# Adding the row beta to the residual input: VectorE in the projection stage, or GpSimd in the routed block

### Which function is being tuned?

```python
# x: (8, 1024, 256) f32, 16 heads of 16
q, k, v = heads(x @ Wq.T + bq), heads(x @ Wk.T + bk), heads(x @ Wv.T + bv)
sim = q @ k.T / sqrt(16) / (abs(temperature) + 0.1)
w = sigmoid(sum_f alpha[f] * sin(2 pi sim / freq[f] + phi[f])); w = w / (w.sum(-1) + 1e-10)
out = heads_back(w @ v) @ Wo.T + bo
attn = (out - mean(out)) / sqrt(var(out) + 1e-5) * gamma + beta
x1 = layernorm(x + attn)               # the residual: x + beta is formed here
y = layernorm(x1 + ffn(x1))            # ffn: 127 routed tokens of each batch pass an attention block
                                       # and an MLP, the rest of them is passed through
```

### Which lines change?

The row beta is loaded in the projection stage. VectorE adds it in place to x once TensorE has turned that batch, SyncE's queue stores the sum to a new scratch array xb_d (1 MB a batch), and the next load of that x buffer is issued behind that store, after v's. VectorE's loop over batches 1 to 7 is written out. The routed block fetches xb_d, laid out by partition, in place of x; its load of beta, GpSimd's add and VectorE's wait for it are gone.

```diff
 project_qkv
+    sp.dma_start(beta_row[:], beta.partition_broadcast(P)).then_inc(b_loaded, 16)
-    def keep(b, split=False):
+    def keep(b, k, more, split=False):
+        sp.wait_ge(x_added, b + 1)
+        sp.dma_start(xb_d[b, :, :, :], x_in[:, k, :, :]).then_inc(x_kept, 16)
         ...                                   # stores of q, v, for b = 0 of the split q
+        if more:
+            sp.wait_ge(x_kept, 16 * (b + 1))
+            load(b + 2, k)
         ...                                   # store of k
-    for each b: sp.wait_ge(x_turned, b + 2); load(b + 2, k); keep(b)
+    for each b: keep(b, k, b < B - 2)
+    sp.wait_ge(x_kept, 16 * B)
     def body(b, split):                       # VectorE
+        dve.wait_ge(x_turned, b + 2)
+        nc.vector.tensor_tensor(x_in[:, b % 2, :, :], x_in[:, b % 2, :, :],
+                                beta_row[:].unsqueeze(1).broadcast_to([P, LT, D]), ALU.add).then_inc(x_added, 1)
         dve.wait_ge(q_summed, b + 1)
-    body(0, True)
-    with dve.Fori(1, B, 1) as b:
-        body(b, False)
+    for b in range(B):
+        body(b, b == 0)
 routed_block
-    for n, v in enumerate((bo, gamma, beta, router_w.rearrange("d o -> (d o)"), ln1, ln2)):
+    for n, v in ((0, bo), (1, gamma), (3, router_w.rearrange("d o -> (d o)")), (4, ln1), (5, ln2)):
-    sp.dma_start(x_in[:], x[n, :, :].rearrange("(t p) d -> p t d", p=P)).then_inc(S["in_loaded"], 16)
+    sp.dma_start(x_in[:], xb_d[n, :, :, :]).then_inc(S["in_loaded"], 16)
-    pool.wait_ge(S["in_loaded"], 112 * front + 112)
-    nc.gpsimd.tensor_tensor(x_in[:], x_in[:], rows[:, 2, :].unsqueeze(1).broadcast_to([P, LT, D]),
-                            ALU.add).then_inc(S["xb_ready"], 1)
-    ready_f("xb_ready")                       # VectorE, before L1229
-CONST_LOADS = 16
+CONST_LOADS = 15
```

More of the change, by code:

```diff
@@ L74, in wait_pos, with project_qkv @@
         eng.wait_ge(sem, value)
-def project_qkv(nc, x, wq, bq, wk, bk, wv, bv, temperature, alpha, phi, q_d, qs_d, k_d, v_d, vs_d, tab_d):
+def project_qkv(nc, x, wq, bq, wk, bk, wv, bv, temperature, alpha, phi, beta, q_d, qs_d, k_d, v_d, vs_d, xb_d, tab_d):
     with ExitStack() as ctx:
@@ L85, in project_qkv @@
         bias = sb("p_bias", [P, 3, KC])
-        bv_row = sb("p_bv_row", [P, D])
+        bv_row, beta_row = sb("p_bv_row", [P, D]), sb("p_beta_row", [P, D])
         temp = sb("p_temp", [P, 5])
@@ L111, in project_qkv @@
         tab_in, tab_step, tab_done, tab_kept, rate_in = sem("tab_in"), sem("tab_step"), sem("tab_done"), sem("tab_kept"), sem("rate_in")
+        x_added, x_kept = sem("x_added"), sem("x_kept")
         totals, tot_ready, tot_kept = sem("totals"), sem("tot_ready"), sem("tot_kept")
@@ L158, in _ @@
                 for b in range(2):
-                    sp.wait_ge(x_turned, b + 2)
-                    load(b + 2, b)
-                    keep(b, b == 0)
+                    keep(b, b, True, b == 0)
                 with sp.Fori(1, B // 2 - 1, 1) as pair:
                     for k in range(2):
[L165 to L169, removed]
+                        keep(2 * pair + k, k, True)
+                keep(B - 2, 0, False)
+                keep(B - 1, 1, False)
                 sp.wait_ge(tot_ready, 1)
@@ L281, in _ @@
                 tabs.close()
-                dve.wait_ge(b_loaded, 80)
+                dve.wait_ge(b_loaded, 96)
                 nc.vector.scalar_tensor_tensor(temp[:, 1:2], temp[:, 0:1], -1.0, temp[:, 0:1], ALU.mult,
@@ L312, in body @@
                 def body(b, split):
+                    dve.wait_ge(x_turned, b + 2)
+                    nc.vector.tensor_tensor(x_in[:, b % 2, :, :], x_in[:, b % 2, :, :], beta_row[:].unsqueeze(1).broadcast_to([P, LT, D]),
+                                            ALU.add).then_inc(x_added, 1)
                     dve.wait_ge(q_summed, b + 1)
@@ L356, in _ @@
                 act.sem_inc(k_ready, 1)
-                act.wait_ge(b_loaded, 80)
+                act.wait_ge(b_loaded, 96)
                 with act.Fori(0, B, 1) as b:
@@ L711, in _, with routed_block @@
                 heads_by_batch(dve, body)
-def routed_block(nc, x, o_d, vs_d, wo_a, bo, gamma, beta, mask, positions, router_w, router_b, wq, wk, wv, wo, w1, w2,
+def routed_block(nc, xb_d, o_d, vs_d, wo_a, bo, gamma, mask, positions, router_w, router_b, wq, wk, wv, wo, w1, w2,
                  ln1, ln2, y_out):
@@ L783, in routed_block @@
                  "att_drawn mixed ms2 dev4 normed2 h2_turned h2_drawn up gelu_ready down var5 dev5 "
-                 "res_ready dense_stored scattered thr_ready xb_ready out_row_ready").split()
+                 "res_ready dense_stored scattered thr_ready  out_row_ready").split()
         S = {n: sem("r_" + n) for n in names}
@@ L878, in body @@
                     passed = 0 if back is None else 3 * back + 1
-                    if front is not None:
-                        pool.wait_ge(S["in_loaded"], 112 * front + 112)
-                        nc.gpsimd.tensor_tensor(x_in[:], x_in[:], rows[:, 2, :].unsqueeze(1).broadcast_to([P, LT, D]),
-                                                ALU.add).then_inc(S["xb_ready"], 1)
                     if back is not None:
@@ L1339, in build @@
     f = lambda n: t[f"L0_ffn_{n}"]
-    tab_d = scratch("tab_d", [H, 4, NF])
+    tab_d, xb_d = scratch("tab_d", [H, 4, NF]), scratch("xb_d", [B, P, LT, D])
     project_qkv(nc, a("x"), a("Wq"), a("bq"), a("Wk"), a("bk"), a("Wv"), a("bv"), a("temperature"),
-                a("alpha"), a("phi"), q_d, qs_d, k_d, v_d, vs_d, tab_d)
+                a("alpha"), a("phi"), a("beta"), q_d, qs_d, k_d, v_d, vs_d, xb_d, tab_d)
     oscillatory_attention(nc, tab_d, q_d, qs_d, k_d, v_d, ph_d, o_d)
-    routed_block(nc, a("x"), o_d, vs_d, a("Wo"), a("bo"), a("gamma"), a("beta"), f("attention_mask"), f("position_ids"),
+    routed_block(nc, xb_d, o_d, vs_d, a("Wo"), a("bo"), a("gamma"), f("attention_mask"), f("position_ids"),
                  f("router_w"), f("router_b"), f("wq"), f("wk"), f("wv"), f("wo"), f("w1"), f("w2"), f("ln1"), f("ln2"), out)
```

### What does the profiler show before the change?

The page is one execution under the profiler, slowest core; times in us unless marked ns, Lnnn a source line. Parts: engine busy times, 40 slices in busy tenths (PEclk is TensorE's granted clock), DMA queues, the critical chain, the costliest instruction groups (busy, mean ns, idle before and its releaser), DMA issues. The chain is left out here.

```text
span 6887.9 us, 128540 instructions
## 1 busy us (share of the span) xinstructions
PE 6057.8 (88%) x48057; PEld 4345.6 (63%) x48057; DVE 5879.6 (85%) x4549; ACT 5853.6 (85%) x5874; POOL 147.9 (2%) x217
## 2 busy tenths in 40 slices
PE   7499999999999999999999999999999999935555
PEld 4366666666666666666666666666666666625444
DVE  5299889988999889988998899889988888858886
ACT  1199999999999999999999999999999999911222
POOL 0000000000000000000000000000000000011000
PEclk8799999999999999999999999999999999966677
DMA  7422112221222112211221122112211111122220
GB/s 267 161 69 80 56 48 66 78 63 47 63 76 69 48 55 79 72 46 50 82 77 47 47 80 78 47 49 74 79 54 47 46 45 48 37 72 54 55 58 21
DMA packets 469580, 463.10 MB, mean 67 GB/s; under 512 B 163636, under 2 KB 351956, under 8 KB 467864
## 3 DMA queue, kind: packets, MB, share of 16 engines
q1 hardware_dynamic: 463512, 448.56, 21.5%
q0 software_dynamic: 5376, 5.30, 0.3%
HBM read 291.45 MB, written 162.14 MB: 66 GB/s over the span
## 5 line engine op out<-in xcount | busy, mean ns | idle before, releaser
L659 ACT ACTIVATE a_wave<-a_ps_turn 128x1024 f32<-128x1024 f32 x5120 | 4903.7, 1356 | 66.0 <-PE a_ps_turn L593 65.7
L593 PE MATMUL a_ps_turn<-a_q_r,a_k_r 64*128 64x512 f32 x20480 | 3384.8, 397 | 358.7 <-ACT a_wave L659 280.2
L676 DVE SCALAR_TENSOR_TENSOR a_weight<-a_wave,a_head_c,a_weight 128x2048 f32<-128x2048 f32 x1536 | 3613.2, 2352 | 81.3 <-DVE a_weight L676 0.5
L593 PE MATMUL a_ps_turn<-a_q_r,a_rounder 64*128 64x512 f32 x20480 | 3237.2, 391 | 4.3 <-issue 4.3
L593 PEld LDWEIGHTS a_ps_turn<-a_q_r,a_k_r 64*128 64x128 f32 x20480 | 1951.7, 184 | 1510.6 <-ACT a_wave L659 828.8
L593 PEld LDWEIGHTS a_ps_turn<-a_q_r,a_rounder 64*128 64x128 f32 x20480 | 1978.5, 185 | 240.6 <-issue 8.9
L676 DVE SCALAR_TENSOR_TENSOR a_weight<-a_wave,a_head_c 128x2048 f32<-128x2048 f32 x512 | 1203.5, 2351 | 559.5 <-ACT a_wave L659 559.5
L653 ACT ACTIVATE a_weight<-a_weight,a_head_c 128x2048 f32<-128x2048 f32 x512 | 1178.5, 2302 | 36.6 <-issue 31.4
L613 PE MATMUL a_ps_out<-a_weight,a_v_r 128*32 128x512 f32 x4096 | 546.4, 605 | 8.4 <-ACT a_weight L653 6.8
L613 PEld LDWEIGHTS a_ps_out<-a_weight,a_v_r 128*32 128x32 f32 x4096 | 80.6, 108 | 195.1 <-issue 184.4
L572 POOL COPY a_head_c<-a_table 128x5 f32 (+1 forms) x128 | 56.8, 444 | 5619.2 <-ACT a_weight L653 5619.2
(11 more groups left out here) (234 smaller groups left out, 2093.9 us busy)
## 6 DMA issues: line engine op xcount, KB each, us to landing
a_q_r<-qs_d SPq DMA_DIRECT2D x256, 320.0 KB
qs_d<-a_q_hl SPq DMA_DIRECT2D x224, 320.0 KB, 5.3
a_k_r<-k_d SPq DMA_DIRECT2D x512, 128.0 KB
a_q_r<-qs_d SPq DMA_DIRECT2D x256, 160.0 KB
k_d<-p_k_hl SPq DMA_DIRECT2D x8, 4096.0 KB, 12.8
a_k_r<-k_d SPq DMA_DIRECT2D x512, 64.0 KB
o_d<-a_out SPq DMA_DIRECT2D x512, 34.0 KB
num<-o_d SPq DMA_DIRECT2D x32, 512.0 KB
```

The lines of the kernel that those rows point to most:

```text
L593: last = nc.tensor.matmul(ps_turn[slot_of(r, s, f)][:, half, :], exact(w(rows[half])), exact(q_r[rows[half], k, f, :]), start=(i == 0), st ...
L659: nc.scalar.activation(wave[:, s // 2 % 2, f, s % 2, :], ps_turn[slot_of(r, s, f)][:].rearrange("p a b -> p (a b)"), ACT.Sin, scale=TURN_I ...
L676: return v.scalar_tensor_tensor(both(weight[:, i, :, :]), both(wave[:, i % 2, f, :, :]), head_c[:, k, f:f + 1], to, ALU.mult, ALU.add)
```

### What were the times without the change?

| What | Value |
|---|---|
| median of 3 runs | 6889.99 us |
| profiled execution: its own time, its span | 6889.63 us, 6887.9 us |
| projection stage, attention stage, routed block (rough ends by the timeline) | 0 to 270, to about 6045, to 6888 us |
| routed block, 6550 to 6600 us: PE, DVE, ACT, POOL busy | 22.20, 47.51, 10.81, 3.94 us of 50 |
| projection, 60 to 100 and 150 to 200 us: share of the DMA engines' time | 0.93, 0.73 |
| GpSimd's add L882, 8 times: shortest, median, longest | 4.504, 4.510, 4.592 us |
| DVE L1168, L1181, L1182, L1185, 8 times each: busy in all | 11.0, 5.6, 14.2, 9.9 us |
| the same four lines: median of one | 0.228, 0.168, 0.168, 0.172 us |
| the same four lines: longest of one | 5.231, 4.431, 4.516, 4.448 us |

### Did it help?

The kernel needs nearly the same time, 0.29% less.

The changed kernel takes 6870.96 us (median of 8 runs, 6864.49 to 6877.74), against 6893.03 us (8 runs, 6884.09 to 6896.45) for the kernel before on the same chip: a ratio of 0.9971, 95% interval 0.9962 to 0.998. The profiled execution took 6871.18 us, with a span of 6869.4 us, 18.5 us less than before.

What follows compares the result with a forecast made beforehand. VectorE was taken to set the pace in the routed block, held up by GpSimd's add; 23 us saved there, about 2.5 us paid in the projection, net 20 us less: 6869 us, range 6858 to 6881.

Steps and rivals of the forecast that it cites:

- GpSimd's addition, on which no wait ends, still holds VectorE up: Routed block: each of 8 GpSimd adds lengthens about one small VectorE instruction, some 35 us in all.
- saves 23 us in the routed block: Routed block: the sum over eight fronts of what comes back once GpSimd's add is gone, 23 us.
- the projection stage pays 2.5 us: Projection stage: cost of VectorE's new add, about 2.5 us, most of it falling into waits for q's sums.
- 4 us each for two fronts in which den was hit: Routed block, first front and the other hit at L1168: about 4 us back each, as TensorE waits for den there.
- about 2.5 us for each of the other six: Routed block, six fronts: about 2.5 us back in each, as not all of the lost time returns.
- VectorE would meet TensorE's projection 1 us early: Third front: VectorE would arrive at about 6279.1, while half of the projection's 32 matmuls ends near 6280.1.
- TensorE waits for VectorE's q: Projection stage, second batch: no gap for the new add, so TensorE is held up 2.3 us.
- The longer wait for k's store: Projection stage: third batch's load stands ahead of k's first store, already awaited 5.66 us; 2.6 us, mostly hidden behind TensorE.
- the strongest way to the other side: Projection stage: 8 MB of stores and later loads keep TensorE waiting for x every batch, 8 times about 5 us; 6907 us.

### Why was the prediction right, and which of its terms were off?

The prediction said that GpSimd's addition, on which no wait ends, still holds VectorE up, that taking it away saves 23 us in the routed block, that the projection stage pays 2.5 us, and that 6869 us (6858 to 6881) remain. Measured: 6870.96 us, 22 us less than before in the medians and 18.5 us in the profiled executions. The kernel before also ran beside the experiments, with medians of 6889.33 us (22 runs) and 6890.01 us (10 runs); against these the gain is 18 to 19 us.

**The main cause: GpSimd's addition made one small VectorE instruction wait for its end in each of the 8 fronts.** A front is the first half of the routed block's work on one batch. An instruction of 0.17 or 0.23 us took 4.4 to 4.5 us there, once 5.23 us; such a lengthened instruction is called a hit below. With the addition alone left out, the kernel before takes 6868.94 us (ratio 0.9972); with an idle addition of the same size put into the changed kernel, 6894.55 us (1.0006 of before). The Trainium skill says it in "SBUF — State Buffer", section "SBUF: two separate sides": VectorE and GpSimd share a pair of ports that one of them holds for a whole instruction, and on VectorE's side it concerns instructions in a two-port mode or, beside a GpSimd instruction that reads SBUF, with two inputs in SBUF. The traces agree: a tensor_scalar from SBUF to SBUF and a scalar_tensor_tensor with two SBUF inputs took 4.4 to 4.5 us (5.23 us in the second front, which the end of this text takes up), while one with an input in PSUM, and the statistics, ran through GpSimd's 4.5 us undisturbed. That the port is what they wait for is the page's account; the traces show no port, and not the mode in which a tensor_scalar ran. That the same addition in the kernel before, moved behind such instructions by one wait, costs nothing (6867.88 us, ratio 0.997) shows that the meeting, not GpSimd's work, is the cost.

**How the saving of the routed block was made up.** Den is the sum by which the attention output is divided; TensorE spreads its reciprocal over the partitions by twice 16 matmuls, VectorE draws the divided output, and TensorE then projects it (multiplies it by Wo). The prediction allowed 4 us each for two fronts in which den was hit and about 2.5 us for each of the other six, as VectorE would meet TensorE's projection 1 us early: 23 us. Measured from the first instruction on den in one front to that in the next, the fronts gave 2.18, 6.43, 2.84, 0.33, 2.78, 0.42 and 3.00 us, and the rest of the span 2.07 us: 20.05 us. The meeting was there, with a wait of 1.13 us in the third front against the 1 us expected. What the prediction left out is that TensorE itself got slower in some fronts. These are the windows of its second spreading of den in the changed kernel, fourth front and fifth (the last but two column is the granted clock):

```profile
6354.55:6358.33 3.78, 3.78 (x17) 3.78 (x18) 1.27 (x8) 0.00 (x0) 0.19 (x1) 0.51 0.01 5
6445.84:6447.89 2.05, 2.05 (x17) 2.05 (x18) 1.28 (x8) 0.00 (x0) 0.19 (x1) 1.00 0.10 31
```

In four of eight fronts (the first, fourth, sixth and eighth) the 16 matmuls took 3.8 us at the lower of the two clock levels, 1.2 GHz; in the kernel before only one front, the second, had 3.40 us and seven had 2.05 us, as here in the fourth:

```profile
6364.03 2.05 PE L934 MATMUL A<-den,spot 128*128 128x128 f32 x16 [1.55 <-DVE o_t L1161]
```

So 1.7 us of those fronts' saving went to TensorE, and VectorE waits for it, in the fourth front of the changed kernel:

```profile
6358.37 1.41 DVE L1162 SCALAR_TENSOR_TENSOR o_t<-num,vs,A 128x512 f32<-128x512 f32 x2 [2.31 <-PE A L935]
```

That is 2.31 us against 0.58 us in the third front, where the spreading took 2.05 us. The first front, whose hit of 4.2 us lay fully on the path, shows the same: 4.2 less 1.7 leaves 2.5 us, near the 2.2 us found. The second front gave more than the 4 us allowed, because its hit was 5.23 us long and its second spreading went from 3.40 to 2.05 us. The 2.07 us of the last stretch hold the eighth front; why it gave more than the fourth and the sixth, with the same slower spreading, is left open.

**The projection's price.** The prediction's term, 2.5 us, was mis-sized: the stage ended 4.0 us later in the profiled pair. In the mean of the three profiles with the new stage (273.10 to 274.59 us) it ended 3.5 us later than in the three with the old one (270.05 to 270.59 us). About 1.9 us came in the second batch, where TensorE waits for VectorE's q, as argued: from the first batch's draw of q to the second's it is 42.4 us in the three new profiles and 40.5 us in the three old ones. The longer wait for k's store stayed hidden, as argued: from the third turning of x to the stage's end it is 188.2 to 188.6 us with either stage. In the profiled pair the other 2.1 us came in the first batch, which the prediction counted as free: the row beta is loaded ahead of x, the first turning of x began at 14.39 instead of 13.60 us, and the first 16 matmuls took 9.65 us at a granted clock of 0.74 instead of 8.60 us at 0.83, so that q was drawn at 31.15 instead of 29.05 us. The later start is the change's (14.35 to 14.76 us in the new profiles, 13.47 to 13.63 us in the old ones); the slower matmuls aren't, as they come and go with either stage. These are the first 16 matmuls in the changed kernel, in the kernel before, in the kernel before without its addition (old stage), and in the changed kernel with the idle addition (new stage):

```profile
21.45 9.65 PE L224 MATMUL p_hi<-p_x_t,p_w_t 128*128 128x512 f32 x16 [3.39 <-ACT p_x_t L369]
20.34 8.60 PE L220 MATMUL p_hi<-p_x_t,p_w_t 128*128 128x512 f32 x16 [3.39 <-ACT p_x_t L363]
20.53 9.37 PE L220 MATMUL p_hi<-p_x_t,p_w_t 128*128 128x512 f32 x16 [3.39 <-ACT p_x_t L363]
21.82 8.83 PE L224 MATMUL p_hi<-p_x_t,p_w_t 128*128 128x512 f32 x16 [3.39 <-ACT p_x_t L369]
```

Of the 3.5 us some 0.9 are so this later start and what follows from it, 1.9 the second batch's q, and the rest lies between that q and the third turning of x, where it wasn't followed further. In the later batches the addition of 2.28 us went into VectorE's wait for TensorE, and the 8 MB of stores cost nothing: the strongest way to the other side, TensorE kept waiting for x in every batch, didn't come about.

The two errors, 3 us too much saved and 1 to 1.5 us too little paid, go the same way, and in the profiled pair 2.45 us of scatter in the attention stage and the head of the routed block went the other way. That the time came within 2 us of the forecast is so in part luck. The attention stage alone differs by several us between executions (5781.6 to 5790.2 us in the six profiles), so errors of this size can be read only stage by stage, not from the total.

### What carries over to other kernels?

A GpSimd addition that nothing waits for can still hold VectorE up for its whole length, and then it stands in no list of waits: look for VectorE lines whose longest instruction is far above their median, and see whether each ends together with a GpSimd instruction. Before the work is moved to another engine or stage, try to move it in time: one wait that put the 4.5 us addition beside VectorE instructions with an operand in PSUM or a single one in SBUF took the kernel before from 6890.01 to 6867.88 us. When time is taken from an engine that sets the pace, subtract its next meeting with the other engines, and look at the clock that TensorE is granted there.

### What did the runs show of the hardware that was not expected?

- The hit is a matter of tenths of a microsecond: with the same program, an addition that started 0.01 us before the last small instruction made it 4.53 us long, and one that started 0.18 us behind its start hit nothing, and its round took 89.2 instead of 92.1 us.
- TensorE's clock in the short second spreading of den followed a pattern: with no hit at all, the full level and the lower one alternate from the third front on, 2.05 and 3.78 us, in the same fronts in the changed kernel and in the old one without its addition. In the old kernel with the addition moved behind the angles they alternate too, but the third front has the lower level. In the kernel before, with its hits, the full level came in seven of eight. Why is left open; no run here separates what decides it.
- In the second front the hit was 5.23 us, and by the records it began 0.63 us before GpSimd's addition, during the issue of GpSimd's gather of mask rows. In the changed kernel, the same instruction ran 0.23 us beside the same gather. This too is left open.
